# Reordering small vector work at layer borders and in the first feed-forward of a fused graph-attention kernel

### What does this kernel compute?

```python
for l in range(3):
    si = x @ attn_w[l, :d]; sj = x @ attn_w[l, d:]
    scores = si[:, :, None] + sj[:, None, :] + attn_b[l]
    scores = jnp.where(scores >= 0, scores, 0.2 * scores)
    scores = jnp.where(mask, scores, -jnp.inf)
    agg = softmax(scores) @ x
    h = layernorm(x + agg, g1[l], beta1[l])
    ff = gelu(h @ W1[l] + b1[l]) @ W2[l] + b2[l]
    x = layernorm(h + ff, g2[l], beta2[l])
```

### What was edited?

Seven edits of order, with no instruction added or dropped. On GpSimd the scaling of the later attention rows moves from between the first layer's far powers 1 and 2 to after power 3, and at a border the third near mask goes ahead of the last far tile's power. On VectorE the shifts of far tiles 2 and 3 go behind the first two hidden low halves, in all layers; in the first layer a weight split and two small row jobs go one block later; at a border the third near score goes ahead of the last far tile's sum. On ScalarE the normalisations of far tiles 2 and 3 go one block later, and the third near exponential goes ahead of the last far tile's normalisation.

```diff
@@ gpsimd
                     step(pool.tensor_tensor(row_s[:, i, 1], row_s[:, i, 1], b2_rows_in[:, i], ALU.add))
+
+            def scaled_rows():
+
                 pool.wait_ge(later_rows_in, 16)
                 pool.wait_ge(k_dots_done, 1)
                 for i in range(1, L):
...
                 if l == 0:
+                    scaled_rows()
                     pool.tensor_tensor(row_s[:, 0:L - 1, 3], row_s[:, 0:L - 1, 3], row_s[:, 0:L - 1, 3], ALU.add)\
                         .then_inc(betas_doubled, 1)
...
-                    for do, r in ((second_power, 0), (mask, 0), (mask, 1), (second_power, 1), (affine, 0), (second_power, 2), (affine, 1),
-                                  (second_power, 3), (mask, 2), (affine, 2), (mask, 3)):
+                    for do, r in ((second_power, 0), (mask, 0), (mask, 1), (second_power, 1), (affine, 0), (second_power, 2), (mask, 2),
+                                  (second_power, 3), (affine, 1), (mask, 3), (affine, 2)):
@@ vector
                 first_sums(B, (2, 3))
                 if l == 0:
                     split_low(next(chunks))
-                first_shift(B, 2)
-                first_shift(B, 3)
                 for k in range(KH):
                     hidden_low(A, k)
+                    if k < 2:
+                        first_shift(B, 2 + k)
                     if l and 2 <= k < (5, 6)[l - 1]:
                         split_low(next(chunks))
-                    elif l == 0 and k == 1:
+                    elif l == 0 and k == 2:
                         split_low(next(chunks))
-                    elif l == 0 and k in (3, 5):
-                        score_rows((k + 1) // 2)
+                    elif l == 0 and k in (4, 6):
+                        score_rows(k // 2)
...
-                    if l + 1 < L and r in (0, UR - 1):
+                    if l + 1 < L and r in (0, 2):
                         scores(HALVES * (l + 1), 1 if r == 0 else 2)
@@ scalar
                     hidden(A, k)
-                    if k in (1, 3):
-                        first_norm(B, 2 + k // 2)
+                    if k in (2, 4):
+                        first_norm(B, 1 + k // 2)
...
                         if r == UR - 1:
                             far_columns(l + 1)
+                            exps(HALVES * (l + 1), UR - 2)
                         second_norm(B, r)
                         if r == 0:
                             exps(HALVES * (l + 1), 0)
                             exps(HALVES * (l + 1), 1)
-                    exps(HALVES * (l + 1), UR - 2)
```

### What did one profiled run look like?

The page is one execution under the profiler, slowest core; times in us unless marked ns, Lnnn a source line. Parts: engine busy times, 40 slices in busy tenths (PEclk is TensorE's granted clock), DMA queues, the critical chain, the costliest instruction groups (busy, mean ns, idle before and its releaser), DMA issues.

```text
span 354.6 us, 5358 instructions; the slowest of 8 cores (350.7 to 354.6 us)
## 1 busy us (share of the span) xinstructions
PE 312.2 (88%) x1790; PEld 220.5 (62%) x1790; DVE 268.1 (76%) x724; ACT 218.9 (62%) x357; POOL 207.6 (59%) x325
## 2 busy tenths in 40 slices
PE   2358999799899699989989969998999799899996
PEld 0346888268378477737737757783774575354485
DVE  3999697868899789868989968966957646936521
ACT  2787597674572376789366337677829346835832
POOL 0417487946947559756793746979978764600000
PEclk9977999989999899999999969999999899999999
DMA  7999803210120000015110002100520000000101
GB/s 179 272 271 183 270 11 97 83 59 7 54 62 0 0 2 0 1 62 177 52 45 28 0 0 70 50 1 0 168 72 1 1 2 1 0 2 0 59 2 59
DMA packets 11437, 21.28 MB, mean 60 GB/s; under 512 B 1425, under 2 KB 8081, under 8 KB 11282
## 3 DMA queue, kind: packets, MB, share of 16 engines
q1 hardware_dynamic: 11120, 20.88, 20.4%
q10 hardware_dynamic: 290, 0.07, 0.1%
HBM read 19.89 MB, written 1.05 MB: 59 GB/s over the span
## 4 chain that ended last, share of the span: by engine, by line
PE 40%; DVE 23%; POOL 22%; issue 6%; ACT 6%; DMA 2%; DVEq 0%; POOLq 0%; ACTq 0%
PE ff L1333 8%; POOL rstd L325 7%; PE agg L1269 7%; PE agg L1309 6%; PE work L1309 6%; DVE prob L581 5%; PE ff L1379 4%; DVE junk L497 4%; POOL prob L352 4%; POOL var_e L324 3%; POOL h L361 2%; POOL h L362 2%; PE work L1359 2%; DVE h L613 2%; PE agg L1392 2%
## 5 line engine op out<-in xcount | busy, mean ns | idle before, releaser
L1269 PE MATMUL agg<-X,prob 128*128 128x257 f32 x288 | 71.7, 401 | 6.0 <-ACT prob L995 4.6
L1333 PE MATMUL ff<-w2s,prob 128*128 128x256 f16 x576 | 66.3, 276 | 3.0 <-DVE prob L636 3.0
L1269 PEld LDWEIGHTS agg<-X,prob 128*128 128x128 f32 x288 | 55.6, 199 | 15.9 <-ACT prob L995 8.2
L352 POOL TENSOR_TENSOR prob<-prob,nbr_t 128x512 f32<-128x512 f32 x43 | 51.1, 1208 | 22.8 <-DVE prob L581 22.8
L1333 PEld LDWEIGHTS ff<-w2s,prob 128*128 128x128 f16 x576 | 56.5, 99 | 11.5 <-DVE prob L636 3.8
L1309 PE MATMUL work<-inT,w1s 128*128 128x512 f16 x192 | 47.5, 390 | 8.3 <-DVE prob L636 7.7
L948 ACT ACTIVATE h<-h,shift,rstd 128x256 f32<-128x256 f32 x48 | 27.5, 596 | 34.3 <-POOL shift L333 27.2
L324 POOL TENSOR_TENSOR var_e<-mv,eps_row 128x1 f32<-128x1 f32 (+1 forms) x66 | 17.3, 263 | 48.7 <-DVE mv L667 23.3
L1309 PE MATMUL agg<-inT,w1s 128*128 128x512 f16 x192 | 44.1, 379 | 0.0
L325 POOL TENSOR_TENSOR rstd<-var_e,neg_half 128x1 f32<-128x1 f32 (+1 forms) x66 | 38.9, 589 | 5.2
L995 ACT ACTIVATE prob<-prob,s 128x512 f32<-128x512 f32 x48 | 33.5, 716 | 13.2 <-POOL prob L352 12.6
(11 more groups left out here) (149 smaller groups left out, 553.4 us busy)
## 6 DMA issues: line engine op xcount, KB each, us to landing
chunk<-in_w SPq DMA_DIRECT2D x20, 512.0 KB, 4.4
prob<-in_adj SPq DMA_DIRECT2D x8, 512.0 KB, 13.6
row_s<-in_rows SPq DMA_DIRECT2D x1, 1536.0 KB, 26.0
h<-in_x SPq DMA_DIRECT2D x2, 512.0 KB, 6.4
nbr<-in_x SPq DMA_DIRECT2D x2, 512.0 KB, 4.0
attn_row<-in_attn_rows SPq DMA_DIRECT2D x1, 512.0 KB, 26.6
out<-nbr_t SPq DMA_DIRECT2D x2, 256.0 KB, 2.1
out<-nbr_t SPq DMA_DIRECT2D x4, 128.0 KB, 1.9
```

Source lines behind the costliest of these rows:

```text
L352: pool.tensor_tensor(prob[:, 1 - half, t], prob[:, 1 - half, t], nbr_t[:, t, half * U:(half + 1) * U], ALU.subtract)\
L1269: ins = pe.matmul(sum_bank[half][r][:, 0:D + 1], prob[:, 1 - half, t, r * P:(r + 1) * P], X[:, t, :], start=(t == 0 or bool(near) and t == ...
L1333: ins = pe.matmul(ff[r % 2][:, 0:D], hid[:, k, i, r * P:(r + 1) * P], w2s[:, slot, j, k], start=(k == 0 and i + j == 0), stop=(k == KH - 1 ...
```

### How fast was the old version?

| | before |
|---|---|
| median of 3 runs | 355.77 us (355.61 to 355.98) |
| the profiled execution, and its span | 356.39 us, 354.6 us |
| TensorE matmul busy | 312.2 us (88%) |
| VectorE busy | 268.1 us (76%) |
| ScalarE busy | 218.9 us (62%) |
| GpSimd busy | 207.6 us (59%) |
| spans of the eight cores | 350.7 to 354.6 us |

### Faster or slower?

The edit saved 1.4% of the run time.

The kernel after takes 350.73 us (350.47 to 351.39, 4 runs) beside 355.69 us for the kernel before, a ratio of 0.9864 (95% interval 0.9847 to 0.9881): 5.0 us faster, with 351.5 us forecast.

A forecast was written before the change was run, and what follows sets the result against it. Where the change acts, waits between engines were taken as the bound. 355.8 - 3.0 (first layer) - 0.8 (other layers) - 0.6 (borders) = 351.4 us; predicted 351.5 us, range 349.8 to 354.0.

The forecast's parts named there:

- The first layer's wait and slow clock go, 3.0 us kept of at most 4.05: First layer, ahead of block 4: TensorE's idle 2.35 us and most of 1.70 us slow matmuls go; 3.0 us counted.
- The deduction of 1 us: First layer: only 3.0 of at most 4.05 us kept, as ScalarE and VectorE then set the pace with normalisations and split.
- The gain is carried on: After the hidden blocks: all gains lie ahead of GpSimd's chain of second powers, which starts as much earlier.
- The scaled rows have to get out of the way: First layer, GpSimd: 2.49 us of scaled rows delay far powers; moving them and the low half's order ends the wait.
- 0.8 us in the other two layers, 0.4 each from the second layer's wait of 0.44: Second and third layers: the same reordering frees the 0.44 us wait ahead of block 4, about 0.8 us together.
- 0.3 us at each border: Two layer borders: the third near tile ends the wait for the broadcast earlier, 0.3 us each, 0.6 us together.
- the last far score 0.4 us later: Borders: third near score (0.74 us) stands ahead of the last sum, so the last far score comes some 0.4 us later.
- TensorE's wait ahead of the third near tile 0.3 us shorter: Borders: with its exponential and mask earlier, TensorE's 1.54 us wait before the third tile shrinks by perhaps 0.3 us.
- The way to the other side: Guards 0.7 us late, clock costing 1.5 us per border, first layer giving 2 us: about 357 us; chance of slower 0.06.

### Why was the prediction right, and which terms were off?

The main cause of the 5.0 us is the order of work in the hidden blocks. VectorE and ScalarE had put work that hangs on late GpSimd powers (the shifts and normalisations of far tiles 2 and 3) ahead of the low and high halves that free TensorE's banks. With that order alone changed, and scaled rows and borders left as they were, the kernel took 350.63 us, a ratio of 0.9865 to before; the full change has 350.73 and 0.9864. The scaled rows and the border edits together add nothing that shows in the total.

**The first layer's wait and slow clock go, 3.0 us kept of at most 4.05: right in mechanism, too small.** The trace gives 3.94 us (14.36 to 10.42 us from the first hidden matmul of half A to the last). The deduction of 1 us for ScalarE's normalisations and VectorE's split was too large; only a wait of 0.10 us for the matmuls of block 7 came of it. About 1.7 us of this gain is clock: between 62 and 74 us the granted clock had a mean of 0.86 in seven of the eight cores, since it dropped from 2.4 to 1.2 GHz after the wait; in the kernel after it is 1.00 in all eight. The gain is carried on, as the forecast said: from the last hidden matmul of half A to the first far sum both kernels take 30.23 us.

**The scaled rows have to get out of the way: only in part.** The forecast named both the scaled rows and the order as what makes the wait. Moving the rows alone brought 2.4 us (ratio 0.9934), but on top of the new order they are worth 0.31 us. The two overlap; they don't add. The order is what matters, and VectorE's alone is not enough: with it the same stretch of the first layer took 12.03 us and the kernel 354.5, because ScalarE waited 1.51 us for a shift with high half 1 behind it, and TensorE 1.22 us for what hangs on that. ScalarE's order without VectorE's was not run.

**0.8 us in the other two layers, 0.4 each from the second layer's wait of 0.44: the sum near, both terms wrong.** The second layer lost 0.16 us: its wait went, but a weight split of 1.69 us ahead of low half 3 made a new one of 0.59 us three blocks on. With the splits one block later the time from block 4 to the last block fell from 5.73 to 4.96 us. The third layer gained 1.18 us: its wait was 1.51 us, not 0.44, as six GpSimd additions (4.74 us) stand ahead of its far powers. The step that failed was to read one layer's row for two, and to stop at the first wait.

**0.3 us at each border: wrong, nothing there.** With the border edits alone the ratio to before was 1.0009 (0.9994 to 1.0024). The forecast had the last far score 0.4 us later and TensorE's wait ahead of the third near tile 0.3 us shorter, and counted the shorter wait as a gain. The score came 0.75 us later and the wait shrank by 0.73 us (1.54 to 0.81), but the tile's matmuls start 13.46 us after the first far sum, where they had started at 13.43. The step that failed is to take the tile for free of the last far score: on ScalarE its exponential stands behind the copies of the far columns, which wait for that score (they start at 113.53 us, the exponential at 113.93), so what the score loses the tile loses. An order with this exponential ahead of those copies was not run.

Of the 0.75 us, moving the score alone costs 0.32 (ratio 1.0017). The other 0.43 came when the mask and the exponential moved too: a two-column far score on VectorE took 1.01 us beside that early mask on GpSimd, for 0.22 in the kernel before, and ended with it (111.42 and 111.41 us). By the Trainium skill ("SBUF — State Buffer", section "SBUF: two separate sides"), a VectorE operation with two SBUF inputs and a GpSimd operation that reads SBUF take turns at a shared pair of ports, and the loser waits for the whole instruction; the trace agrees with its two ends 0.01 us apart.

**The way to the other side, about 357 us with the borders' guards 0.7 us late, the clock there lower and 2 us from the first layer: it did not come.** The guard (four small columns that VectorE makes after the last far score, and which the scores from the fifth tile on need) did come 0.75 us late at the first border, 15.84 us after the first far sum for 15.08. That cost nothing, since in six of the eight cores the third tile's matmuls still ended behind it (median 16.25 us, 16.36 before), and the fifth score came at 18.08 us for 18.02. Those matmuls ran at the same lower clock as before (2.96 us for 2.92 in the slowest cores), and the first layer gave 3.94 us and not 2.

The sum by the measured stretches: 3.94 - 0.16 + 1.18 - 0.08 + 0.13 = 5.0 us. The forecast of 4.4 was 0.6 short: the first layer was undersold by 0.9 us, the third layer by 0.8 and the rest by 0.1, while the borders were oversold by 0.7 and the second layer by 0.6. That the total came within 0.8 us is in part luck: 1.3 us of misses one way stood against 1.8 us the other way.

### What carries over to other kernels?

Where an engine frees the buffers of the engine that sets the pace, look at what stands ahead of that freeing in its program order: anything that waits for a third engine belongs behind it, on every engine of the chain, since one engine left in the old order gave back most of the gain (354.5 us for 350.6). After the first wait is gone, follow the ring on by as many blocks as there are banks: the next thing in line (here a 1.7 us weight split) becomes the new wait. When a piece of work is moved ahead of another to start it sooner, check on every engine that nothing it waits for is moved back by it. Small VectorE work on a critical path should not be scheduled beside a long GpSimd operation that reads SBUF; the small one may take the long one's time.

### What was not expected of the hardware?

The same wait had two prices. Core 2 of the kernel before, 60 to 80 us:

```profile
66.35 2.76 PE L1309 MATMUL work<-inT,w1s 128*128 128x512 f16 x12 [2.35 <-DVE prob L636]
```

It waited the same 2.35 us as the slowest core, but its twelve matmuls took 2.76 us and not 4.45: the clock stayed at its full level. From the first hidden matmul of half A to the last the first layer took 12.7 us in that core and 14.2 to 14.4 in the other seven. The two kernels with changes at the borders alone have these hidden blocks and this wait as they were, and there three and five of the eight cores kept the full clock. So of 24 cores with a wait of 2.35 to 2.38 us, 15 fell and 9 didn't. With the scaled rows moved alone seven cores waited 1.67 to 1.70 us and kept the full clock, and the one that waited 2.00 us fell. The Trainium skill ("TensorE: Matmul & The Clock Gate", section "What's actually happening") has the clock switched between these two levels by how busy the engine has been; here the same wait of 2.35 us was followed by a fall in some cores and passed without one in others.

Nor was a core that kept the clock ahead by all of the 1.7 us. In the kernel before, core 2 took 18.91 us for the first border, where the median is 18.02, since its clock stayed at the lower level longer there: it was granted 0.50 from 114 to 118 us and 0.72 in the four behind, where the slowest core has 0.81 and 0.76 from 118 and from 122 us on. From its first hidden matmul to that of the second layer it was ahead of the others by 0.8 us. In the kernel with all border edits alone it is 0.7 us, and the slowest core there (353.1 us) is one that had kept the full clock in the first layer. In the kernel after all cores keep the clock in the first layer and the first border still takes 18.08 us. Why the clock at the border goes with that in the first layer in one kernel and not in the other stays open.

A move that is only of order also changed the length of what it did not touch: the split beside the scaled rows took 2.09 us, and 1.19 us once they had moved; the second shift beside the moved rows took 1.21 us, where it had taken 0.99 before.
